# Moving three tasks off GpSimd in a fused decoder layer: the context add and the sum of squares to TensorE, the even products to VectorE

## The chip, the cores and the metric

One core of one Trainium2 chip. The metric is the device time of one launch in microseconds (us); lower is better. Engines are TensorE (PE, its weight loads PEld), VectorE (DVE), ScalarE (ACT), GpSimd (POOL) and SyncE (SP, which issues most transfers).

## The reference

x and ctx are 16 sequences of 256 rows by 512 columns, in float32. Three blocks follow each other, each with a residual:

```
x = x + rec(layernorm(x))         # r = silu(x Wr), f = sigmoid(x Wf), c = silu(x Wc)
                                  # h_t = f_t h_{t-1} + (1 - f_t) c_t along the 256 rows
                                  # rec = (r * rmsnorm(h) * scale) Wo
x = ctx + xattn(layernorm(x), ctx) + x    # theta, phi, g projections, softmax, layernorm over
                                  # a whole sequence, relu, out projection + bias, + ctx
x = x + ffn(layernorm(x))         # layernorm, product with a ternary matrix, bias
```

The scan for h is an associative scan: a tree up over pairs of rows, and down again. rmsnorm needs the sum over 512 columns of h squared.

## The kernel before, in words

Two sequences make a pair, eight pairs in all. The work is a software pipeline written out by hand: every engine has its own program, and semaphores alone order them. After a first pass (weights are loaded and split into a high and a low part, and pair 0 is scanned and mixed), a loop turn i runs `back(i, 0)` and `back(i, 1)`, here the first and the second half of a turn, and then `finish(i)`. There are seven turns (six in a loop and one after it), and last two halves without gates, here the tail. A half does attention and ffn of one sequence of the pair before; between its steps TensorE computes gate products of pair i as fills (`FILLS`, counts written by hand), VectorE and GpSimd scan. `finish` ends the scan of pair i (`mix` on VectorE) and multiplies by Wo (`mix_out` on TensorE), which I call the mix.

float32 products are made of three fp32r products: high by high, low by high, high by low. The tiles `cz_hi` and `cz_lo` hold the context split in this way, `ch` and `cl` are their halves, `W[0..4]` are PSUM banks.

What the change touches:
- `ctx_plus` (L530 to 535): GpSimd adds `res` to `cx` for a whole half (128x1024), and VectorE's `residual_2` (L1432) waits for that (`cx_done`) and adds the product in W[1], W[2] and the bias.
- `even_g` (L450 to 454): GpSimd multiplies `gs`, (f - 1) of the even rows, by c of the even rows. ScalarE makes (f - 1) in `gate_f` (L660). Four per pair: two before `norm_t`, one between `norm_c` and `fin_sum`, one after `fin_sum`; all are used in `even_join` at the mix.
- `sum_sq` (L510 to 515): GpSimd adds four tiles of squares (128x512) that ScalarE made (L675) into one; TensorE then sums over partitions with four products of one column (L938), between the first and the second part of the mix product.
- GpSimd also does the top levels of the scan (`top`, `top_back`, L479 to L498 and 355, 357), small powers (L443), `fin_sum` (L550), one `ctx_low` and the first `rh_lo` (L591). VectorE has the levels below, softmax row work (L1365, L1373), the low parts, and at the mix L1249, L1257, L1262 and L1267.
- SP loads the next context into `cx` when `residual_2` has read it (`load_ctx`).

Of the kernel before, what the change touches and what calls it, by code (L numbers as in the profile page):

```python
# [48 lines left out]
def build(nc, x, ctx_in, wr, wf, wc, wo, ln_scale, theta_w, theta_b, phi_w, phi_b, g_w, g_b,  # L49
# [22 lines left out]
    with stack:  # L72
# [7 lines left out]
        ident = sb("ident", [P, P])  # L80
# [109 lines left out]
        f_less_done = sem("f_less_done")  # L190
# [21 lines left out]
        hsq_done = sem("hsq_done")  # L212
# [20 lines left out]
        cx_done = sem("cx_done")  # L233
# [134 lines left out]
        def _(sp):  # L368
# [12 lines left out]
            def load_ctx(n):  # L381
                need(sp, x2_done, n * ST)
                sp.dma_start(cx[:, :, :], ctx_rows[:, bass.ds(n * ST, ST), :]).then_inc(ctx_here, 16)
# [48 lines left out]
        def _(pool):  # L432
# [4 lines left out]
            pool.affine_select(out=ident[:, :], in_=ident[:, :], compare_op=ALU.not_equal, fill=1.0,  # L437
# [11 lines left out]

            def even_g(t, e):  # L450

                pool.wait_ge(f_less_done, t * KT + (e + 1))
                pool.wait_ge(c_done, t * KT + (e + 1))
                pool.tensor_tensor(gs[:, e, :], gs[:, e, :], cs[:, e, 0:D:2], ALU.mult).then_inc(g0_done, 1)  # L454
# [55 lines left out]
            def sum_sq(t):  # L510

                for e in range(1, KT):
                    pool.wait_ge(sq_done, t * KT + (e + 1))
                    need(pool, hsq_done, t * (KT - 1) + (e - 1))
                    pool.tensor_tensor(fs[:, 0, :], fs[:, 0, :], fs[:, e, :], ALU.add).then_inc(hsq_done, 1)

# [13 lines left out]

            def ctx_plus(n, b):
                pool.wait_ge(ctx_lo_done, n * ST + ST)
                pool.wait_ge(x1_done, n * ST + ST)
                pool.tensor_tensor(cx[:, :, :], cx[:, :, :], res[:, b * ST:(b + 1) * ST, :], ALU.add)\
                    .then_inc(cx_done, 1)
# [17 lines left out]
            def back(i, b, gates, load_next):  # L553

                n = i * 2 + (b - 2)
                if b == 1:
                    ctx_low(n, 0)
                if gates and b == 1:
                    up_product_f(pool, i, 1)
                    up_join(pool, i, 1)  # L560
                if b == 0 and load_next:
                    norm_x(i + 1)
                ctx_plus(n, b)
                if gates and b == 0:
                    even_g(i, 0)
                    even_g(i, 1)
                if gates and b == 1:
                    top(i, TOP, TOP + 2)
                norm_t(n)
                if gates and b == 1:  # L570
                    top(i, TOP + 2, LEVELS)
                    top_back(i)
                if gates and b == 0:
                    for e in range(2):
                        up0_product_c(i, e)
                        up0_product_f(i, e)
                    up0_product_c(i, 2)
                    up0_product_f(i, 2)
                norm_c(n)
                if gates and b == 0:  # L580
                    even_g(i, 2)
                fin_sum(n, b)
                if gates and b == 0:
                    up0_product_c(i, 3)
                    up0_product_f(i, 3)
                    even_g(i, 3)

            def finish(t):

                pool.wait_ge(rh_hi_done, t * KT + 1)  # L590
                pool.tensor_tensor(rh_lo[:, 0, :], r2[:, 0, :], f32(rh_hi[:, 0, :]), ALU.subtract)\  # L591
                    .then_inc(rh_lo0_done, 1)
                sum_sq(t)
                norm_m(t)
                for s in range(ST):
                    ctx_low(t * 2, s)
                norm_b(t * 2, 0)
                norm_b(t * 2 + 1, 1)
# [7 lines left out]
            for e in range(KT):  # L606
                even_g(0, e)
# [18 lines left out]
        def _(act):  # L626
# [28 lines left out]
            def gate_f(t, e):  # L655
                need(act, hsq_mm, t)
                need(act, down0_h, t * KT)
                gate(t, F, e, fs, tf_done)
                act.wait_ge(tf_done, t * KT + (e + 1))
                act.activation(gs[:, e, :], fs[:, e, 0:D:2], ACT.Copy, bias=-0.5, scale=0.5).then_inc(f_less_done, 1)  # L660
                act.wait_ge(f_less_done, t * KT + (e + 1))
                act.activation(fs[:, e, :], fs[:, e, :], ACT.Copy, bias=0.5, scale=0.5).then_inc(f_done, 1)
# [207 lines left out]
        def _(pe):  # L870
# [58 lines left out]
            def mix_out(t, next_x):  # L929
# [6 lines left out]
                pe.wait_ge(hsq_done, t * (KT - 1) + (KT - 1))  # L936
                for q in range(QT):
                    mm = pe.matmul(W[4][:, q:q + 1], fs[:, 0, q * P:(q + 1) * P], avg[:, 0:1], start=True, stop=True)  # L938
# [97 lines left out]

            def attn_out(n):
                cuts = [slice(o * P, (o + 1) * P) for o in range(ST)]
                pe.wait_ge(relu_hi_done, n + 1)
                for o, cut in enumerate(cuts):  # L1040
                    pe.matmul(W[1 + o][:, :], pj_hi[:, 3, cut], th_hi[:, :], start=True, stop=False)
# [78 lines left out]
            def back(i, b, with_gates):  # L1120
# [22 lines left out]
                mean_over(n)  # L1143
                fill(fills[5])
# [26 lines left out]
        def _(dve):  # L1171
# [41 lines left out]
            def up0_left(t, e):  # L1213
# [5 lines left out]
                   .then_inc(up0_g, 1)  # L1219

# [211 lines left out]
            def residual_2(n, b):  # L1432
                dve.wait_ge(cx_done, n + 1)
                for o in range(ST):
                    dve.wait_ge(out_mm, n * ST + (o + 1))
                    dve.scalar_tensor_tensor(out=res[:, b * ST + o, :], in0=W[1 + o][:, :],
                                             scalar=out_bc[:, o:o + 1], in1=cx[:, o, :],
# [236 lines left out]
```

## Time and profile before

| | before |
|---|---|
| median of 3 runs | 876.94 us (875.84 to 877.6) |
| profiled execution, span | 878.6 us (the page gives no other time of that execution) |
| TensorE matmul busy | 758.1 us, 86% |
| VectorE busy | 713.7 us, 81% |
| ScalarE / GpSimd busy | 423.4 us, 48% / 405.7 us, 46% |
| mean granted clock of TensorE | 0.964 |

Busy is a mean over the whole span. A turn takes about 102 us, and the engine that sets its pace changes within it. In the views below, "start us, us" are the start from the span's beginning and the duration; a bracket at the end of a row is the idle time of that engine ahead of the instruction and who ended it. Clock is the share of 2.4 GHz that was granted.

### The profile page before, as it was taken

To read this page: it belongs to the slowest core of one execution; us is meant where nothing else is said; L and a number is where in the kernel's file an instruction comes from. 1 tells how busy PE (TensorE), PEld (TensorE's weight loads), DVE (VectorE), ACT (ScalarE), POOL (GpSimd) and SP (SyncE) were. 2 spreads that over 40 slices of the span, in tenths; PEclk is the share of its full clock that TensorE was granted. 3 is DMA by queue.
4 is the path that set the end of the run, shared out by engine and by line. 5 is a ranking of instruction groups with operands and counts; after the bars stand their busy time and mean duration, and the time that the engine had idled before them with its cause. 6 is when DMAs were issued, how large, how long until landed. Compare 5 with 4: busy or idle time off the path is not lost.

```text
span 878.6 us, 11319 instructions
## 1 busy us (share of the span) xinstructions
PE 758.1 (86%) x3392; PEld 586.5 (67%) x3392; DVE 713.7 (81%) x1359; ACT 423.4 (48%) x837; POOL 405.7 (46%) x494
## 2 busy tenths in 40 slices
PE   3968998789986998879987899869988799878986
PEld 3845876578764786558764787647865587646775
DVE  5885879887899779897798878997798957987765
ACT  4442666156633566326661566335663266414541
POOL 0355336652647417462356526474174623565131
PEclk9987999989999999989999899999999899998999
DMA  7401101020101202011010201012020100111010
GB/s 249 158 23 50 49 24 49 26 94 1 46 25 48 72 0 72 24 48 48 24 48 25 94 0 47 25 48 72 0 72 24 48 1 25 48 32 41 0 49 25
DMA packets 22998, 40.65 MB, mean 46 GB/s; under 512 B 2880, under 2 KB 3520, under 8 KB 22976
## 3 DMA queue, kind: packets, MB, share of 16 engines
q1 hardware_dynamic: 21216, 40.37, 13.5%
q10 hardware_dynamic: 1760, 0.01, 0.1%
q8 instruction: 11, 0.18, 0.1%
q14 instruction: 11, 0.09, 0.0%
HBM read 31.99 MB, written 8.39 MB: 46 GB/s over the span
## 4 chain that ended last, share of the span: by engine, by line
PE 39%; DVE 30%; issue 14%; POOL 14%; DMA 1%; ACT 1%; DVEq 0%; POOLq 0%; ACTq 0%
PE z L901 6%; PE z L905 6%; PE z L902 6%; POOL fin L550 3%; PE work L924 2%; DVE cs L1234 2%; DVE cs L357 2%; DVE prob L1373 2%; PE work L917 2%; DVE tt L355 2%; DVE r L1262 2%; PE work L918 2%; DVE pt_lo L1267 2%; DVE cs L1226 2%; POOL tt L483 2%
## 5 line engine op out<-in xcount | busy, mean ns | idle before, releaser
L443 POOL TENSOR_TENSOR per_row<-per_row,minus_half 128x2 f32<-128x2 f32 (+1 forms) x48 | 38.6, 804 | 136.7 <-DVE per_row L1306 61.6
L917 PE MATMUL work<-wo_hi,pt_hi 128*128 128x512 f32 x128 | 64.1, 501 | 31.1 <-ACT pt_hi L678 31.1
L454 POOL TENSOR_TENSOR gs<-gs,cs 128x256 f32<-128x256 f32 x32 | 31.2, 978 | 89.8 <-DVE cs L1204 89.8
L918 PE MATMUL work<-wo_lo,pt_hi 128*128 128x512 f32 x128 | 60.2, 470 | 0.0
L737 ACT ACTIVATE prob<-work,per_row 128x512 f32<-128x512 f32 x64 | 43.2, 687 | 34.8 <-DVE per_row L1365 34.8
L917 PEld LDWEIGHTS work<-wo_hi,pt_hi 128*128 128x128 f32 x128 | 30.3, 237 | 43.0 <-ACT pt_hi L678 33.4
L901 PE MATMUL z<-xt_hi,wr_hi 128*128 128x512 f32 x128 | 53.0, 414 | 3.1 <-DVE r L1204 2.1
L924 PE MATMUL work<-wo_hi,pt_lo 128*128 128x512 f32 x128 | 47.4, 434 | 7.2 <-DVE pt_lo L1267 5.7
L747 ACT ACTIVATE th_hi<-gt 128x512 fp32r<-128x512 f32 x16 | 10.1, 631 | 89.5 <-DVE gt L1424 89.5
L1394 DVE TENSOR_TENSOR pt_lo<-work,pt_hi 128x512 fp32r<-128x512 f32 x64 | 41.5, 683 | 13.9 <-ACT pt_hi L743 13.9
L901 PE MATMUL z<-xt_hi,wf_hi 128*128 128x512 f32 x128 | 51.8, 405 | 0.3 <-DVE xt_lo L1198 0.3
L901 PE MATMUL z<-xt_hi,wc_hi 128*128 128x512 f32 x128 | 51.6, 403 | 0.0
L462 POOL TENSOR_TENSOR tt<-fs,cs 128x256 f32<-128x256 f32 x32 | 35.0, 1094 | 33.9 <-DVE cs L1204 23.0
L905 PE MATMUL z<-xt_lo,wf_hi 128*128 128x512 f32 x128 | 50.4, 394 | 0.0
L905 PE MATMUL z<-xt_lo,wc_hi 128*128 128x512 f32 x128 | 50.4, 394 | 0.0
L905 PE MATMUL z<-xt_lo,wr_hi 128*128 128x512 f32 x128 | 50.4, 394 | 0.0
L902 PE MATMUL z<-xt_hi,wc_lo 128*128 128x512 f32 x128 | 50.3, 393 | 0.0
L902 PE MATMUL z<-xt_hi,wr_lo 128*128 128x512 f32 x128 | 50.3, 393 | 0.0
L902 PE MATMUL z<-xt_hi,wf_lo 128*128 128x512 f32 x128 | 50.2, 393 | 0.0
L675 ACT ACTIVATE fs<-cs 128x512 f32<-128x512 f32 x32 | 19.9, 622 | 62.2 <-DVE cs L1257 62.2
L550 POOL TENSOR_TENSOR fin<-res,bias_bc 128x512 f32<-128x512 f32 x32 | 47.9, 1517 | 0.0
L743 ACT ACTIVATE pt_hi<-work 128x512 fp32r<-128x512 f32 x64 | 33.1, 603 | 23.6 <-PE work L1014 23.6
(195 smaller groups left out, 2405.2 us busy)
## 6 DMA issues: line engine op xcount, KB each, us to landing
x_in<-in_x_dram SPq DMA_DIRECT2D x8, 1024.0 KB, 5.3
res<-in_x_dram SPq DMA_DIRECT2D x16, 512.0 KB, 3.4
cx<-in_ctx_dram SPq DMA_DIRECT2D x16, 512.0 KB, 3.5
out_dram<-fin SPq DMA_DIRECT2D x16, 512.0 KB, 2.8
prob<-in_L_attn_Wf_dram SPq DMA_DIRECT2D x1, 1024.0 KB, 9.5
res<-in_L_attn_Wr_dram SPq DMA_DIRECT2D x1, 1024.0 KB, 13.5
prob<-in_L_ffn_weight_dram SPq DMA_DIRECT2D x1, 1024.0 KB, 5.3
res<-in_L_attn_Wo_dram SPq DMA_DIRECT2D x1, 1024.0 KB, 5.3
```

Source lines behind the costliest of these rows:

```text
L443: pool.tensor_tensor(out_ap, in_ap, minus_half[:, 0:width], ALU.pow).then_inc(done, 1)
L462: pool.tensor_tensor(product, fb, ca, ALU.mult).then_inc(up0_t, 1)
L550: pool.tensor_tensor(fin[:, s, :], res[:, b * ST + s, :], bias_bc[:, :], ALU.add)\
L737: act.activation(prob[:, k, :], SC[k][:, :], ACT.Exp, bias=nmax[:, k:k + 1], accum_out=rsum[:, k:k + 1]).then_inc(exp_done, 1)
L743: act.activation(pt_hi[:, k, :], W[k][:, :], ACT.Copy).then_inc(pt_hi_done, 1)
L901: pe.matmul(bank[:, :], w_hi[m][:, k, cut], xt_hi[:, k, :], start=(k == 0), stop=False)
L902: pe.matmul(bank[:, :], w_lo[m][:, k, cut], xt_hi[:, k, :], start=False, stop=False)
L905: mm = pe.matmul(bank[:, :], w_hi[m][:, k, cut], xt_lo[:, k, :], start=False, stop=(k == KT - 1))
L917: pe.matmul(Y[q][:, :], rh_hi[:, k, cut], wo_hi[:, k, :], start=(k == 0), stop=False)
L918: pe.matmul(Y[q][:, :], rh_hi[:, k, cut], wo_lo[:, k, :], start=False, stop=False)
L924: mm = pe.matmul(Y[q][:, :], rh_lo[:, k - 1, q * P:(q + 1) * P], wo_hi[:, k - 1, :], start=False, stop=(k == KT))
L1394: dve.tensor_tensor(pt_lo[:, k, :], W[k][:, :], f32(pt_hi[:, k, :]), ALU.subtract)\
```

## The change

The context add, the even products and the sum of squares are no longer GpSimd's. TensorE adds the split context into W[1] and W[2] with the identity as the stationary side (four products of 512 columns a half, right behind `mean_over`), so that the attention output accumulates on it, and `residual_2` adds `res` in its place. TensorE also takes the sum over the four tiles of squares, 16 products of one column in place of 4. VectorE makes (f - 1) c of the even rows in one instruction behind the one that does the odd rows; ScalarE's copy of (f - 1) is gone. The load of the next context waits for `ctx_lo_done` in place of `x2_done`.

```diff
-        ident = sb("ident", [P, P])
+        ident_r = sb("ident", [P, P], F32R)
+        ident = f32(ident_r[:, :])
...
             def load_ctx(n):
-                need(sp, x2_done, n * ST)
+                need(sp, ctx_lo_done, n * ST)
...
-            def even_g(t, e):
-                pool.wait_ge(f_less_done, t * KT + (e + 1))
-                pool.wait_ge(c_done, t * KT + (e + 1))
-                pool.tensor_tensor(gs[:, e, :], gs[:, e, :], cs[:, e, 0:D:2], ALU.mult).then_inc(g0_done, 1)
...
-            def sum_sq(t):
-                for e in range(1, KT):
-                    pool.wait_ge(sq_done, t * KT + (e + 1))
-                    need(pool, hsq_done, t * (KT - 1) + (e - 1))
-                    pool.tensor_tensor(fs[:, 0, :], fs[:, 0, :], fs[:, e, :], ALU.add).then_inc(hsq_done, 1)
...
-            def ctx_plus(n, b):
-                pool.wait_ge(ctx_lo_done, n * ST + ST)
-                pool.wait_ge(x1_done, n * ST + ST)
-                pool.tensor_tensor(cx[:, :, :], cx[:, :, :], res[:, b * ST:(b + 1) * ST, :], ALU.add)\
-                    .then_inc(cx_done, 1)
...
-                act.activation(gs[:, e, :], fs[:, e, 0:D:2], ACT.Copy, bias=-0.5, scale=0.5).then_inc(f_less_done, 1)
-                act.wait_ge(f_less_done, t * KT + (e + 1))
...
-                pe.wait_ge(hsq_done, t * (KT - 1) + (KT - 1))
+                pe.wait_ge(sq_done, t * KT + KT)
                 for q in range(QT):
-                    mm = pe.matmul(W[4][:, q:q + 1], fs[:, 0, q * P:(q + 1) * P], avg[:, 0:1], start=True, stop=True)
+                    for e in range(KT):
+                        mm = pe.matmul(W[4][:, q:q + 1], fs[:, e, q * P:(q + 1) * P], avg[:, 0:1], start=(e == 0),
+                                       stop=(e == KT - 1))
...
+            def add_ctx(n):
+                for o in range(ST):
+                    pe.matmul(W[1 + o][:, :], ident_r[:, :], ch[o], start=True, stop=False)
+                    pe.matmul(W[1 + o][:, :], ident_r[:, :], cl[o], start=False, stop=False)
...
-                    pe.matmul(W[1 + o][:, :], pj_hi[:, 3, cut], th_hi[:, :], start=True, stop=False)
+                    pe.matmul(W[1 + o][:, :], pj_hi[:, 3, cut], th_hi[:, :], start=False, stop=False)
...
                 mean_over(n)
+                add_ctx(n)
                 fill(fills[5])
...
                    .then_inc(up0_g, 1)
+                dve.scalar_tensor_tensor(out=gs[:, e, :], in0=fs[:, e, 0:D:2], scalar=-1.0, in1=cs[:, e, 0:D:2],
+                                         op0=ALU.add, op1=ALU.mult).then_inc(g0_done, 1)
...
-                dve.wait_ge(cx_done, n + 1)
...
-                                             scalar=out_bc[:, o:o + 1], in1=cx[:, o, :],
+                                             scalar=out_bc[:, o:o + 1], in1=res[:, b * ST + o, :],
```

The order of the instructions at the three places that matter most. A row is line, operation, output and inputs (`out<-moving,stationary` for TensorE), size, and what it waits for. TensorE in the second half of a turn, from the gate fill ahead of the mean (L1031) to the second moment (L1035), before:

```order
L901 MATMUL z<-xt_hi,wr_hi 128x512
L902 MATMUL z<-xt_hi,wr_lo 128x512
L905 MATMUL z<-xt_lo,wr_hi 128x512
L1031 MATMUL work<-t_s,avg 128x1 [waits t_mean_done]
L901 MATMUL z<-xt_hi,wr_hi 128x512
L902 MATMUL z<-xt_hi,wr_lo 128x512
L905 MATMUL z<-xt_lo,wr_hi 128x512
L1035 MATMUL work<-t_s,avg 128x1 [waits t_sec_done]
```

And now, where the lines have other numbers (the mean is L1000, the second moment L1004):

```order
L1000 MATMUL work<-t_s,avg 128x1 [waits t_mean_done]
L1008 MATMUL work<-cz_hi,ident 128x512
L1009 MATMUL work<-cz_lo,ident 128x512
L1008 MATMUL work<-cz_hi,ident 128x512
L1009 MATMUL work<-cz_lo,ident 128x512
L868 MATMUL z<-xt_hi,wr_hi 128x512
L869 MATMUL z<-xt_hi,wr_lo 128x512
L872 MATMUL z<-xt_lo,wr_hi 128x512
L1004 MATMUL work<-t_s,avg 128x1 [waits t_sec_done]
```

Four products of 512 columns stand between the mean and the second moment that were not there. TensorE in the mix, from the last low products of the first part to the second part, before:

```order
L924 MATMUL work<-wo_hi,pt_lo 128x512 [waits rh_lo_done]
L924 MATMUL work<-wo_hi,pt_lo 128x512
L938 MATMUL work<-avg,fs 128x1 [waits hsq_done]
L938 MATMUL work<-avg,fs 128x1 x3
L917 MATMUL work<-wo_hi,pt_hi 128x512 [waits rh_hi_done,x3_done]
L918 MATMUL work<-wo_lo,pt_hi 128x512
```

And now:

```order
L891 MATMUL work<-wo_hi,pt_lo 128x512 [waits rh_lo_done]
L891 MATMUL work<-wo_hi,pt_lo 128x512
L906 MATMUL work<-avg,fs 128x1 [waits sq_done]
L906 MATMUL work<-avg,fs 128x1 x15
L884 MATMUL work<-wo_hi,pt_hi 128x512 [waits rh_hi_done,x3_done]
L885 MATMUL work<-wo_lo,pt_hi 128x512
```

Sixteen products of one column in place of four, and the wait is for ScalarE's squares in place of GpSimd's sum. GpSimd around the end of the first half, before:

```order
L443 TENSOR_TENSOR per_row<-per_row,minus_half 128x2 [waits x3_done,c_ve_done]
L454 TENSOR_TENSOR gs<-gs,cs 128x256 [waits c_done,f_less_done]
L41 REGISTER_ALU [waits x2_done]
L550 TENSOR_TENSOR fin<-res,bias_bc 128x512 [waits stored]
L550 TENSOR_TENSOR fin<-res,bias_bc 128x512
L459 REGISTER_ALU
L462 TENSOR_TENSOR tt<-fs,cs 128x256 [waits fx_lo_done,c_done,f_done]
L469 TENSOR_TENSOR fs<-fs 128x256 [waits up0_g,up0_t]
L454 TENSOR_TENSOR gs<-gs,cs 128x256 [waits c_done,f_less_done]
```

And now:

```order
L441 TENSOR_TENSOR per_row<-per_row,minus_half 128x2 [waits x3_done]
L526 REGISTER_ALU
L41 REGISTER_ALU [waits x2_done]
L529 TENSOR_TENSOR fin<-res,bias_bc 128x512 [waits stored]
L529 TENSOR_TENSOR fin<-res,bias_bc 128x512
L451 REGISTER_ALU
L454 TENSOR_TENSOR tt<-fs,cs 128x256 [waits fx_lo_done,c_done,f_done]
L461 TENSOR_TENSOR fs<-fs 128x256 [waits up0_g,up0_t]
```

The two even products are gone from both sides of `fin_sum`.

## Rows read from the trace of the kernel before

**Rows 1.** Stretches of the third turn: length, busy us by engine, clock, DMA share, GB/s.
```profile
290.20:330.90 40.70, 40.70 (x197) 33.35 (x198) 30.37 (x69) 25.44 (x52) 12.52 (x12) 1.00 0.11 39
...
377.80:381.95 4.15, 0.38 (x2) 0.00 (x0) 4.12 (x8) 1.31 (x3) 0.45 (x1) 1.00 0.43 126
```
**Rows 2.** Chain that ended last: the second residual of the first half, five turns.
```profile
330.74 1.43 DVE res L1436 x4
...
434.22 1.43 DVE res L1436 x4
...
536.18 1.43 DVE res L1436 x4
...
638.18 1.43 DVE res L1436 x4
...
741.54 1.43 DVE res L1436 x4
```
**Rows 3.** Chain that ended last: the one-column products, and one 512-column product.
```profile
289.41 0.79 PE work L938 x8
...
304.65 0.23 PE z L901
```
**Rows 4.** Instructions of one line, ns min/median/max: L1262 (mix), L1218 (odd rows).
```profile
L1262 DVE TENSOR_TENSOR r<-r,cs x32: 680/685/1782, 72.6 to 796.0; 128x512 f32<-128x512 f32 x32
...
L1218 DVE SCALAR_TENSOR_TENSOR cs<-fs,cs x32: 411/426/1157, 26.1 to 749.1; 128x256 f32<-128x256 f32 x32
```
**Rows 5.** Timeline around the softmax of both halves, VectorE and TensorE.
```profile
315.18 0.86 DVE L1373 TENSOR_SCALAR prob<-prob,per_row 128x512 f32<-128x512 f32 x2
...
351.30 2.02 DVE L1373 TENSOR_SCALAR prob<-prob,per_row 128x512 f32<-128x512 f32 x2
...
354.56 1.97 PE L1014 MATMUL work<-ident,prob 128*128 128x128 f32 x16 [0.77 <-DVE prob L1373]
```
**Rows 6.** Timeline where the first half meets the second, GpSimd and VectorE.
```profile
337.25 0.75 POOL L454 TENSOR_TENSOR gs<-gs,cs 128x256 f32<-128x256 f32 x1
...
342.17 1.20 POOL L454 TENSOR_TENSOR gs<-gs,cs 128x256 f32<-128x256 f32 x1
...
343.75 1.97 DVE L319 TENSOR_TENSOR tt<-fs,cs 128x512 f32<-128x512 f32 x1
```
**Rows 7.** Timeline from the mean of the second half to the scan's way down.
```profile
362.49 0.38 PE L1031 MATMUL work<-t_s,avg 128*128 128x1 f32 x2 [0.53 <-DVE t_s L1404]
...
363.56 0.38 PE L1035 MATMUL work<-t_s,avg 128*128 128x1 f32 x2
...
364.39 0.56 POOL L443 TENSOR_TENSOR t_s<-t_s,minus_half 128x1 f32<-128x1 f32 x1
...
372.60 0.67 DVE L355 TENSOR_TENSOR tt<-fs,cs 128x248 f32<-128x248 f32 x1 [1.51 <-POOL cs L357]
```
**Rows 8.** Timeline of the mix in the third turn, GpSimd, VectorE and TensorE.
```profile
381.95 0.80 PE L917 MATMUL work<-wo_hi,pt_hi 128*128 128x512 f32 x1 [3.77 <-ACT pt_hi L678]
...
384.88 5.13 POOL L515 TENSOR_TENSOR fs<-fs 128x512 f32<-128x512 f32 x3
...
387.10 3.45 DVE L1267 TENSOR_TENSOR pt_lo<-r,pt_hi 128x512 fp32r<-128x512 f32 x2
...
390.61 0.74 PE L924 MATMUL work<-wo_hi,pt_lo 128*128 128x512 f32 x2 [0.95 <-DVE pt_lo L1267]
```
**Rows 9.** Granted clock around the mix of two turns (columns as in rows 1).
```profile
177.20:184.00 6.80, 5.96 (x14) 4.71 (x15) 6.80 (x11) 4.55 (x9) 5.79 (x3) 0.50 0.01 5
...
382.00:385.40 3.40, 3.40 (x8) 2.73 (x9) 3.40 (x8) 3.09 (x6) 3.40 (x2) 0.50 0.00 0
385.40:391.30 5.90, 4.54 (x19) 2.92 (x19) 5.90 (x6) 1.67 (x3) 4.31 (x3) 1.00 0.00 0
...
393.00:395.00 2.00, 2.00 (x7) 1.51 (x6) 1.38 (x4) 0.00 (x0) 2.00 (x3) 0.50 0.61 227
```
**Rows 10.** Timeline of the first pass: the four even products on GpSimd.
```profile
43.39 5.35 POOL L454 TENSOR_TENSOR gs<-gs,cs 128x256 f32<-128x256 f32 x4
```

More of the change, by code:

```diff
@@ L189, in build @@
         r_done = sem("r_done")
-        f_less_done = sem("f_less_done")
         f_done = sem("f_done")
@@ L211, in build @@
         sq_done = sem("sq_done")
-        hsq_done = sem("hsq_done")
         rh_done = sem("rh_done")
@@ L232, in build @@
         ctx_lo_done = sem("ctx_lo_done")
-        cx_done = sem("cx_done")
         g_mm = sem("g_mm")
@@ L436, in _ @@
             pool.wait_ge(ident_zero, 1)
-            pool.affine_select(out=ident[:, :], in_=ident[:, :], compare_op=ALU.not_equal, fill=1.0,
+            pool.affine_select(out=ident_r[:, :], in_=ident[:, :], compare_op=ALU.not_equal, fill=1.0,
                                base=0, pattern=[[-1, P]], channel_multiplier=1).then_inc(const_done, 1)
@@ L562, in back @@
                     norm_x(i + 1)
[L563 to L566, printed above, removed]
                 if gates and b == 1:
@@ L579, in back @@
                 norm_c(n)
-                if gates and b == 0:
-                    even_g(i, 2)
                 fin_sum(n, b)
@@ L585, in back @@
                     up0_product_f(i, 3)
-                    even_g(i, 3)
             def finish(t):
@@ L592, in finish @@
                     .then_inc(rh_lo0_done, 1)
-                sum_sq(t)
                 norm_m(t)
@@ L605, in _ @@
                 up0_product_f(0, e)
-            for e in range(KT):
-                even_g(0, e)
             top(0, TOP, LEVELS)
```

## The prediction

> **What bounds the kernel now.** I read the page's busy times first, then the chain of waits for the pace of a turn, then each stretch of one turn by itself, and the timeline where stretches meet. Busy shares alone say little: in the table above TensorE has 86% and VectorE 81%, so each has stretches of its own. In the third turn these are plain [rows 1]. From 290.20 to 330.90 TensorE is busy for 40.70 of 40.70 us at clock 1.00: whatever is added there is paid in full, whatever another engine saves there gains nothing. From 330.90 on VectorE and GpSimd set the pace, until TensorE stands still from 377.80 to 381.95 and then does the mix. The pace is read from the second residual of the first half [rows 2]: 434.22 - 330.74 = 103.48 us for one turn, 101.96 and 102.00 for the next two, 103.36 for the one after. These two are the only long ones of the seven, and their 1.5 us comes back below.
>
> **TensorE's additions, seven turns.** (a) The context costs four products of 512 columns a half. One takes 0.23 us in the chain [rows 3], so 4 x 0.233 = 0.93 us. In the first half they lie in the full stretch: **+0.93 a turn**. (b) The sum of squares: eight records (each product makes two) take 0.79 us, 0.10 each [rows 3]; 16 products make 32 records, so 24 x 0.10 = **+2.4 a turn**, in front of the second part of the mix, behind which comes the full stretch of the next turn. Nothing covers it.
> On the second price a rule of the Trainium skill speaks against the rows: TensorE: Matmul & The Clock Gate, section Back-to-back issue gap, puts a product of up to 64 columns at about 25 ns, which would make 24 records 0.6 us and the sum below smaller by 1.8 us a mix. The rows show 0.10 and each product here loads its own 128 columns of weights, so I take 0.10.
>
> **What GpSimd gives back.** Its work slows VectorE where both read SBUF: L1262 at the mix takes 0.685 us, and 1.78 at most, which are those beside a GpSimd add [rows 4]; two L1373 take 0.86 us in the first half and 2.02 in the second, where the context add ran just before and into them [rows 5].
> (c) In the first half the context add and the even products lie under TensorE's full stretch: 0. The even product ahead of `fin_sum` takes 0.75 us [rows 6]; in its place VectorE spends 0.35 on the new instruction ahead of the variance that releases both. And the new instruction behind `up0_left(3)` may wait for `fin_sum`, which VectorE waits for anyway. Together 0, with 0.3 either way.
> (d) Second half. The fourth even product (1.20 us, 342.17) is in front of `ctx_low`, and L319 pays 1.97 us beside that one [rows 6]; I take 0.5 earlier for the high part's low product (theta). L1373 gets 1.16 us back, of which TensorE, whose gate fills end 0.77 before the transposes could start [rows 5], passes on 0.77 and VectorE's own order about 1.0. So the mean (L1031) comes 1.5 us earlier. Then the four context products, 0.93 us, stand between the mean and the second moment L1035, now 1.07 apart with VectorE's answer ready just then [rows 7]: 0.9 later. GpSimd's small power at 364.39 waits for that, in the middle of the scan's top, and VectorE waits 1.51 us for the end of that top at 372.60 [rows 7]. So of 1.5 only **-0.6 a turn** arrives.
> (e) The mix. The adds of squares on GpSimd (5.13 us) run beside VectorE's L1262 and two L1267 (3.45) [rows 8]. At 0.685 each [rows 4] these give back 1.10 + 2.08 = 3.2 us, and the last low part is ready some 3.05 earlier. But TensorE gets its first high part at 381.95 [rows 8] and starts at half clock, 0.50 until 385.4 [rows 9]: 24 products, 8 of them at 0.43 and 16 at 0.233, end about 389.2 in place of 391.3, a gain of 2.1 and not 3.05, since TensorE has become the bound. In the first turn the half clock lasts twice as long, from 177.20 to 184.00 [rows 9], as in two others; there the same count gives 1.1; in the four short ones it gives 2.1 to 2.5. Mean over seven, (4 x 2.35 + 3 x 1.1) / 7: **-1.8 a turn**.
> Sum: 0.93 + 2.4 + 0 - 0.6 - 1.8 = +0.93 a turn, **+6.5** in seven.
>
> **The clock behind the squares.** In the first long turn the clock was 1.00 up to 391.3 and 0.50 from 393 to 395 [rows 9], that is 1.2 GHz in place of 2.4, after TensorE had waited 0.95 us for the last low part [rows 8] and done the one-column products. It then had dense work at half speed, and the turn lost 1.5 us [rows 2]. No row shows TensorE with nothing but one-column products for 3.2 us. The bounds are 0 (the clock does not fall behind them, and the wait ahead of them is gone) and 1.5 a mix, or 3.0 if the low clock lasts as long as it did from 177.20 [rows 9]; I take 1.5 in every mix, because both falls came behind a short wait and only 0.8 us of such products, and now there are 3.2 of them. Two of eight mixes pay it already, so **+9.0**.
>
> **First pass and tail.** In the first pass the four even products (5.35 us from 43.39 [rows 10]) run beside VectorE; four instructions of 0.35 come in their place, some of them in gaps: -0.8 (0 to -1.5). The squares add 2.4. **+1.6.** In the tail each half puts 0.93 between mean and second moment; in the first the wait for VectorE's answer hides all but 0.2, in the second five fills (`WARM`) hide that answer already: **+1.1.**
> ScalarE loses 32 copies; it is no bound: 0. The earlier context load and the wait of `residual_2` that goes: 0, neither ended a wait in the chain. The 32 new VectorE instructions take 0.42 us each, 1.16 at most beside GpSimd, by the same shape on the odd rows [rows 4].
>
> 6.5 + 9.0 + 1.6 + 1.1 = +18.2 on the profiled 878.6; the median of the runs, 876.94, is 1.7 less, and 876.94 + 18.2 = **895**.
>
> **Rivals.**
> - *The clock stays up* (0.20). One-column products alone do not bring it down, and since the 0.95 us wait ahead of them goes [rows 8], even the two falls go: 876.94 + 6.5 + 1.6 + 1.1 - 3.0 = 883. Against it: nearly half of that stretch was such products, not the wait.
> - *The relief reaches the end*, and the kernel gets faster (0.08). It decides where TensorE starts the mix: if the clock is up at its first product, TensorE is no longer the bound there and the whole 3.05 arrives; if the second moment is not on the way either, so does the 1.5. Then 0.93 + 2.4 - 1.5 - 3.05 = -1.2 a turn, -8.5 in seven, + 1.6 + 1.1 - 3.0: 868. For it: VectorE really is blocked there. Against it: the still stand from 377.80 to 381.95 [rows 1] has another cause, the scan's way down, and the change does not shorten it.
> - *The squares are nearly free* (0.03): their weight loads hide behind the products ahead, and the 24 records cost nothing in place of 2.4. From 883 this takes 8 x 2.4 = 19: 864. Against it: eight records in 0.79 us in the chain [rows 3]. The rule of the Trainium skill named above (TensorE: Matmul & The Clock Gate) would give most of it, 8 x 1.8, so 869.
> - *The low clock lasts twice as long* (0.09), because it falls before the squares end and they run at half speed too: 8 x 1.5 more, 907. For it: in the first turn the half clock ahead of the mix did last two such stretches [rows 9].
>
> **Numbers.** The forecast itself (889 to 901) has 0.60. The range that leaves out the two fast cases and most of the last one is **880 to 903**. What a measurement can tell from no change is about 0.2%, 1.75 us: faster 0.12 (two fast cases and a little of the 883 case), within it 0.04 (the low end of the 883 case), slower 0.84.
>
> **What would show it.** The one-column group has 256 records in place of 64, and its time in the chain is near 3.2 us a mix; the clock is 0.50 for some 3 us behind each; the turn is near 104 us in place of 102.4. VectorE's L1373 and the last L1267 are back at 0.45 and 0.69; the small power in the second half waits for the second moment. It is wrong if the clock behind the squares is 1.00, if the mix's first part ends more than 2.5 us earlier than now, or if the turn is under 102 us.

## The result, and the profile after

**902.93 us** (median of four runs, 902.49 to 905.99) against 877.27 before (875.84 to 879.14): **1.029 times the time before, 95% interval 1.028 to 1.031**, +25.7 us. It is slower, as forecast, and 8 us beyond the forecast of 895, 0.07 us inside the upper end of the range (903). The two profiled executions lie 22.1 us apart (spans 900.7 and 878.6); the working below is on these. That is a low figure for the pair: 900.7 is the shortest span of the changed kernel's four runs (up to 904.1), and 878.6 is longer than every other span of the kernel before on record (875.5 to 878.4).

From the page after: the first block's busy times, the chain's shares by engine, and from the costliest groups GpSimd's small power.

```profile
PE 799.7 (89%) x3648; PEld 634.2 (70%) x3648; DVE 682.5 (76%) x1391; ACT 408.7 (45%) x805; POOL 303.0 (34%) x422
...
PE 49%; DVE 27%; issue 12%; POOL 9%; ACT 2%; DMA 1%; DVEq 0%; POOLq 0%; ACTq 0%
...
L441 POOL TENSOR_TENSOR t_s<-t_s,minus_half 128x1 f32<-128x1 f32 x16 | 12.1, 757 | 192.1 <-DVE t_s L1396 192.1
```

VectorE and GpSimd did get less to do. Half of the chain is TensorE now. The small power (L441) waits for the second moment in every half, as the last part of the prediction said it would.

Instructions of one line, ns min/median/max, after: L1239 and L1244 are the lines that were L1262 and L1267 (mix: the product with r, and its low part), L1350 was L1373 (softmax).

```profile
L1239 DVE TENSOR_TENSOR r<-r,cs x32: 677/684/687, 72.7 to 814.4; 128x512 f32<-128x512 f32 x32
L1244 DVE TENSOR_TENSOR pt_lo<-r,pt_hi x24: 678/692/1587, 75.8 to 815.7; 128x512 fp32r<-128x512 f32 x24
L1350 DVE TENSOR_SCALAR prob<-prob,per_row x64: 468/484/491, 111.9 to 875.4; 128x512 f32<-128x512 f32 x64
```

The relief is real: the longest L1239 takes 0.687 us, where 1.782 stood before [rows 4], and no L1350 is above 0.49, where two together took 2.02 [rows 5]. It is not complete: the first L1244 of each mix runs beside GpSimd's own low part (L563) and still takes 1.17 us or more, 1.59 in the first pass.

Now the pace. The chain that ended last, after (start us, us, what): the one-column products of the squares (L906) and the second residual of the first half (L1412).

```profile
82.86 3.46 PE work L906 x32
...
292.52 3.79 PE work L906 x32
...
340.47 1.43 DVE res L1412 x4
...
398.10 3.57 PE work L906 x32
...
444.60 1.44 DVE res L1412 x4
...
494.82 0.79 PE work L884
...
503.16 3.47 PE work L906 x32
...
818.32 3.92 PE work L906 x32
```

The same chain of the kernel before at the squares of two mixes, and from its timeline the last group of one-column products.

```profile
85.62 0.79 PE work L938 x8
...
391.34 0.79 PE work L938 x8
```
```profile
801.83 0.95 PE L938 MATMUL work<-avg,fs 128*128 128x1 f32 x8
```

A turn falls into two stretches. From the start of the squares to the residual it took 330.74 - 289.41 = 41.33 us before [rows 2, 3]; after, 340.47 - 292.52 = 47.95 and, one turn on, 444.60 - 398.10 = 46.50. From the residual to the next squares it took 391.34 - 330.74 = 60.60 before; after, 398.10 - 340.47 = 57.63. So the change gains 3 us in the second stretch and loses 5.2 to 6.6 in the first, against a first stretch at full clock. Two of the seven before were 1.5 longer already, those that the prediction names. Over the seven turns the squares' start moves from 801.99 - 85.62 = 716.4 apart (the chain's start; the timeline shows a group of this kind 0.16 earlier) to 818.32 - 82.86 = 735.5: **+19.1**. The first pass gains 2.8 (82.86 against 85.62), and what lies behind the last squares loses 5.8 (82.4 against 76.6).

Where the first stretch has two lengths the clock has two lengths. Stretches after, around the squares of two mixes (columns as in rows 1).

```profile
292.60:295.60 3.00, 3.00 (x29) 3.00 (x28) 0.00 (x0) 0.00 (x0) 0.00 (x0) 0.98 0.47 175
295.60:302.40 6.80, 6.80 (x21) 5.53 (x21) 2.44 (x6) 0.00 (x0) 3.50 (x3) 0.50 0.00 0
```
```profile
398.10:401.20 3.10, 3.10 (x30) 3.10 (x30) 0.00 (x0) 0.00 (x0) 0.00 (x0) 1.00 0.45 169
401.20:404.80 3.60, 3.60 (x12) 2.92 (x12) 1.76 (x6) 0.00 (x0) 2.85 (x3) 0.53 0.00 0
404.80:408.00 3.20, 3.20 (x24) 2.88 (x23) 1.55 (x3) 1.50 (x3) 0.66 (x1) 1.00 0.00 0
```

TensorE is busy throughout, and behind (or in) the squares its clock goes from 1.00 to 0.50, from 2.4 to 1.2 GHz. The half clock follows in all eight mixes: for about 3.4 us in three, for about 6.8 in five. In the five long ones it fell 0.8 to 1.6 us before the squares ended (in the first view near 295.5, with squares to 296.3); in the three short ones it fell 0.35 us before their end (401.3 and 401.7 in the second view) or behind it.

### The profile page after: what moved, and what is told of

Read it like the earlier page. It is cut to its first block, busy times and chain, and to the rows that moved or that the text cites. A ratio compares the mean times of both kernels' runs of the same rounds, so it can differ in the third digit from the quotient of the medians.

```text
span 900.7 us, 11678 instructions
## 1 busy us (share of the span) xinstructions
PE 799.7 (89%) x3648; PEld 634.2 (70%) x3648; DVE 682.5 (76%) x1391; ACT 408.7 (45%) x805; POOL 303.0 (34%) x422
## 4 chain that ended last, share of the span: by engine, by line
PE 49%; DVE 27%; issue 12%; POOL 9%; ACT 2%; DMA 1%; DVEq 0%; POOLq 0%; ACTq 0%
PE z L868 6%; PE z L869 5%; PE z L872 5%; PE work L884 5%; PE work L885 4%; PE work L891 4%; PE work L906 3%; DVE cs L355 2%; DVE cs L1203 2%; DVE tt L353 2%; DVE cs L1211 2%; POOL tt L475 1%; PE z L847 1%; DVE cz_lo L1437 1%; PE work L983 1%
## 5 line engine op out<-in xcount | busy, mean ns | idle before, releaser
L441 POOL TENSOR_TENSOR per_row<-per_row,minus_half 128x2 f32<-128x2 f32 (+1 forms) x48 | 38.6, 805 | 199.0 <-DVE per_row L1283 73.2
L884 PE MATMUL work<-wo_hi,pt_hi 128*128 128x512 f32 x128 | 67.2, 525 | 29.6 <-ACT pt_hi L645 29.6
L441 POOL TENSOR_TENSOR t_s<-t_s,minus_half 128x1 f32<-128x1 f32 x16 | 12.1, 757 | 192.1 <-DVE t_s L1396 192.1
L885 PE MATMUL work<-wo_lo,pt_hi 128*128 128x512 f32 x128 | 63.9, 499 | 0.0
L884 PEld LDWEIGHTS work<-wo_hi,pt_hi 128*128 128x128 f32 x128 | 32.4, 253 | 40.3 <-ACT pt_hi L645 29.4
L612 ACT ACTIVATE xt_hi<-z 128x512 fp32r<-128x512 f32 x24 | 13.2, 588 | 79.3 <-PE z L847 79.3
```

Of the source, the lines that this page charges most:

```text
L441: pool.tensor_tensor(out_ap, in_ap, minus_half[:, 0:width], ALU.pow).then_inc(done, 1)
L884: pe.matmul(Y[q][:, :], rh_hi[:, k, cut], wo_hi[:, k, :], start=(k == 0), stop=False)
L885: pe.matmul(Y[q][:, :], rh_hi[:, k, cut], wo_lo[:, k, :], start=False, stop=False)
```

## The experiments

Theory A, as it came out of this: the 24 extra records and the half clock behind them carry the loss; the context products cost what they take in the first half, and in the second put off the scan's top. The rivals put the loss on the context products, on VectorE's added instructions, or give the clock no cost. Each kernel is compared with the kernel before on the same chip (878.7 to 879.8 us there; the changed kernel was not run again beside them, and its ratio puts it at 904 to 906).

| run | us | ratio to before | 95% interval |
|---|---|---|---|
| e1 squares back | 880.32 | 1.001 | 1.000 to 1.003 |
| e2 context back | 899.60 | 1.024 | 1.021 to 1.027 |
| e3 even products back | 905.72 | 1.031 | 1.029 to 1.032 |
| e4 squares in the first part | 932.35 | 1.059 | 1.057 to 1.062 |
| e5 e1, context later | 871.18 | 0.991 | 0.989 to 0.993 |
| e6 squares in four runs | 892.97 | 1.018 | 1.015 to 1.021 |
| e7 squares of one record | 873.32 | 0.995 | 0.993 to 0.997 |
| e8 dense work ahead of the mix | 899.98 | 1.024 | 1.019 to 1.029 |
| e9 e7 with its constant | 873.66 | 0.994 | 0.993 to 0.996 |
| e10 e9, context later | 863.51 | 0.982 | 0.980 to 0.984 |
| e11 e10, context split | 860.84 | **0.981** | 0.979 to 0.983 |
| e12 e6, context later and split | 893.01 | 1.016 | 1.014 to 1.017 |

**Undoing one part at a time.** e1 has GpSimd's three adds of squares again:

```diff
-                for q in range(QT):
-                    for e in range(KT):
-                        mm = pe.matmul(W[4][:, q:q + 1], fs[:, e, q * P:(q + 1) * P], avg[:, 0:1], start=(e == 0), ...
+                for q in range(QT):
+                    mm = pe.matmul(W[4][:, q:q + 1], fs[:, 0, q * P:(q + 1) * P], avg[:, 0:1], start=True, stop=True)
...
+                    pool.tensor_tensor(fs[:, 0, :], fs[:, 0, :], fs[:, e, :], ALU.add).then_inc(hsq_done, 1)
```

> The changed kernel with the sum of squares given back to GpSimd (three adds, then four one-column products); the context products and VectorE's even products stay. Theory A (the 24 extra one-column records, 2.7 us a mix, and the half clock behind them, 1.45 us a mix, carry the loss, and the relief of VectorE at the mix is worth 1.9): 903 - 8 x (2.7 + 1.45 - 1.9) = 885, squares 0.8 us a mix in the chain, granted clock of the span back near 0.964. Rival B (the context products carry the loss, the clock costs nothing that is on the path): 903 - 8 x (2.7 - 1.9) = 897 or above.

880.32 us: with the squares the whole loss goes, their relief of VectorE at the mix counted in, and what the context and the even products gain and lose cancels. The chain of e1 (L914 are the one-column products, L1419 the second residual):

```profile
288.09 0.79 PE work L914 x8
...
330.35 1.43 DVE res L1419 x4
...
390.10 0.79 PE work L914 x8
```

From squares to residual 42.26, **0.93 more than the 41.33 before: the four context products** (0.70 to 0.94 in the five turns in which the clock stays up in both kernels). From there to the next squares 59.75, 0.85 less than before. It came 5 us under theory A's number, which had the half clock at its short length in every mix.

e2 gives the context back to GpSimd (`add_ctx` out, `ctx_plus` and its wait in), e3 the even products, with ScalarE's copy of (f - 1):

```diff
-                dve.scalar_tensor_tensor(out=gs[:, e, :], in0=fs[:, e, 0:D:2], scalar=-1.0, in1=cs[:, e, 0:D:2],
-                                         op0=ALU.add, op1=ALU.mult).then_inc(g0_done, 1)
+                pool.tensor_tensor(gs[:, e, :], gs[:, e, :], cs[:, e, 0:D:2], ALU.mult).then_inc(g0_done, 1)
```

> The changed kernel with the context added by GpSimd again; squares on TensorE and even products on VectorE stay. Theory A: TensorE's full first half gets 0.93 us a turn back; in the second half the 0.9 between mean and second moment goes, and about 1.0 of it is lost again because VectorE's softmax instructions run beside the GpSimd add: 903 - 7 x 0.93 - 1 = 895 to 897. Rival B (the context products and the wait for the second moment that they put off are the main loss): 885 or less. Rival C (what the four products cost is all given back in the second half): 901 to 903.

> The changed kernel with the even half of (f - 1) c made by ScalarE and GpSimd again; context and squares on TensorE stay. Theory A: nothing in the first half, 0.5 us a turn lost at the start of the second, 0.8 lost in the first pass: 903 + 7 x 0.5 + 0.8 = 907. Rival D (the added VectorE instructions are a loss where VectorE sets the pace): 900 or less.

e2: 899.60, some 6 us under the changed kernel, as A had it and far from rival B's 885. Not all of that is the context's: behind the squares of e2 the half clock is a long one in three mixes, in the changed kernel in five, and in the first pass there is none. The 0.93 rests on e1. e3: 905.72, the changed kernel's place. In the total the even products show in neither direction, neither A's +4 nor rival D's gain. In the trace they do:

```profile
340.38 1.43 DVE res L1427 x4
...
391.21 0.80 PE work L901
...
399.73 3.46 PE work L923 x32
```

From the residual to the mix e3 takes 391.21 - 340.38 = 50.83, the changed kernel 390.69 - 340.47 = 50.22: 0.6 a turn lost, near A's 0.5. The clock hides it. The first part of the mix is 1.1 longer in e3 (8.52 against 7.41), where the half clock ahead of it lasts 6.8 us; behind the squares the half clock is a short one in all seven later mixes, falls there after the squares have ended, and gives most of the loss back.

**What the squares cost: records, or the clock?** e4 and e6 keep every product and spread them. In e4 each four stand behind the mix products of their row block, in the first part:

```diff
-            def mix_part(t, tiles):
+            def mix_part(t, tiles, between=None):
...
+                    if between is not None and k < KT:
+                        squares(t, k)
```

> The changed kernel with the same 16 one-column products a mix, but each four of them right behind the mix products of the same row block, not all in one go between the first and the second part. Theory A (a run of nothing but one-column products is what the clock falls behind): the clock stays 1.00 behind the first part, and 1.45 us a mix comes back; the records cost what they cost: 903 - 11.6 = 891, and down to 880 if the records hide in TensorE's waits for the next row block. Rival E (the fall of the clock has another cause, the products of the mix or the transposes behind them, or costs nothing on the path): 900 to 903, half clock behind the first part as now.

932.35: A was wrong, and by sign. A stretch of the first part in e4, and its one-column products in the chain:

```profile
408.00:412.00 4.00, 4.00 (x15) 3.52 (x14) 1.93 (x3) 0.93 (x2) 0.00 (x0) 0.50 0.29 109
```
```profile
405.19 1.50 PE work L880 x8
```

The clock, already at 0.50 from the standstill ahead of the mix, did not come up before the first part was over; eight records took 1.50 us there instead of 0.79. So the place matters: e4 put them where the clock had yet to rise. e6 spreads them where it has risen, in four runs of eight between the dense products of the second part:

```diff
+                    if q0 is not None and k in (1, 2, 3):
+                        squares(t, k)
...
+                squares(t, 0)
```

> The changed kernel with the 16 one-column products in four runs of four (eight records), the first where they all are now, the other three between the 512-column products of the second part of the mix. Theory A (it takes a run of 3.5 us of nothing but one-column products to bring the clock down): no half clock behind them, 18 us of 903 back, 885 to 889. Rival E (after e4: records thin out the dense products, in short runs too): half clock through the second part and behind it as in the changed kernel, 900 to 910.

892.97, some 11 us under the changed kernel with the same number of records. The stretch of the squares in e6 and the one behind it:

```profile
290.00:296.20 6.20, 6.20 (x45) 5.69 (x44) 0.00 (x0) 0.00 (x0) 0.00 (x0) 1.00 0.23 85
296.20:303.00 6.80, 6.80 (x38) 5.37 (x37) 4.56 (x12) 3.69 (x8) 4.23 (x4) 1.00 0.47 154
```

No half clock followed in any of the eight mixes. This separates the two costs: the records are still there, and without the half clock behind them some 11 us are gone. It is under A's 14 to 18; the sums come 2 us later here, and where the rest went was not tried.

e7 halves the records, and with them the run: the squares are written as fp32r, so that a product is one record.

```diff
-                    act.activation(fs[:, e, :], cs[:, e, :], ACT.Square).then_inc(sq_done, 1)
+                    act.activation(sq_r[e][:, :], cs[:, e, :], ACT.Square).then_inc(sq_done, 1)
...
-                        mm = pe.matmul(W[4][:, q:q + 1], fs[:, e, q * P:(q + 1) * P], avg[:, 0:1], start=(e == 0),
+                        mm = pe.matmul(W[4][:, 2 * q:2 * q + 2], sq_r[e][:, q * P:(q + 1) * P], avg_r[:, 0:2], start=(e == 0),
```

> The changed kernel with the squares written as fp32r into four idle 512-column tiles (theta's and phi's high and low), so that each of the 16 products makes one record and not two (its moving operand has two equal columns); the mean of squares is then of rounded squares. Theory A (a record costs its weight load, 0.10): 1.7 us a mix in place of 3.5, 903 - 8 x 1.75 = 889, with the half clock behind them as now; 871 if it stays up behind the shorter run. Rival F (the time goes with the products and not with the records, or an fp32r load costs twice as much): 903.

> e7 with the constant tile of 1/128 filled rightly (in e7 it held zeros, so every mean over it was zero). Theory A (16 records cost half of 32, and a run of 1.7 us does not bring the clock down): as e7, 871 to 875, no half clock behind the squares. Rival H (e7's clock and pace came from its zeros): 880 or more, half clock behind some of the runs.

873.32 with e7's constant tile at zero, and with the constant right in e9 873.66: **the change with this one edit is faster than the kernel before** by 0.6%. The chain of e9 (L909 are the one-column products, L1415 the second residual), and the stretch between them:

```profile
285.63 1.68 PE work L909 x16
...
328.75 1.43 DVE res L1415 x4
```
```profile
285.63:328.75 43.12, 43.12 (x216) 35.81 (x216) 28.95 (x70) 23.88 (x48) 8.24 (x8) 1.00 0.13 42
```

Sixteen records take 1.68 us, 0.105 each, and the clock is 1.00 behind them, in this mix as in the other seven. The stretch now adds up: 41.33 + 0.93 (context) + (1.68 - 0.79) = 43.15 against 43.12.

**What the mix's first part is bound by.** e8 leaves the squares alone and fills TensorE's standstill ahead of the mix:

```diff
             def mix_out(t, next_x):
...
+                    pe.wait_ge(r_done, t * KT + 2)
+                    keep_warm(14)
```

> The changed kernel with 14 dense 512-column products into an idle bank, results unused, in TensorE's standstill ahead of every mix but the first (3.8 us in the second turn shown). Theory A (with GpSimd's adds gone TensorE at half clock is the bound of the mix's first part): first part at 1.00 clock, about 1.7 us a mix shorter where the low clock is 3.4 us long, 903 - 7 x 1.7 = 891; the half clock behind the squares stays. Rival G (VectorE's products and low parts are the bound there anyway, or the products are themselves in the way of the first part): 901 to 905.

899.98, with a wide interval, between the two theories. The products ahead of the first part in e8, one row of that part, and the part as a whole; last, where it starts in the changed kernel:

```profile
386.29 3.38 PE L899 MATMUL z<-xt_hi,wr_hi 128*128 128x512 f32 x14
...
393.24 0.73 PE L891 MATMUL work<-wo_hi,pt_lo 128*128 128x512 f32 x2 [0.77 <-POOL pt_lo L563]
```
```profile
390.20:397.20 7.00, 6.21 (x26) 4.56 (x27) 6.75 (x12) 4.84 (x9) 2.94 (x1) 1.00 0.00 0
```
```profile
390.69 0.50 PE L884 MATMUL work<-wo_hi,pt_hi 128*128 128x512 f32 x1 [3.79 <-ACT pt_hi L645]
```

At full clock the first part takes 7.0 us in place of the 7.4 of the changed kernel (390.69 to 398.10), not 5.7: TensorE now waits 0.77 for GpSimd's low part. So the half clock ahead of the mix costs 0.4 us where it is a short one, as here. In the one later mix of the changed kernel where it is a long one it costs 1.3 (503.16 - 494.82 = 8.34). Behind the squares the clock still falls in all seven of these mixes.

**The context products.** e5 is e1 with `add_ctx(n)` moved from ahead of `second_over(n)` to behind it.

```diff
-                add_ctx(n)
                 fill(fills[5])
                 second_over(n)
+                add_ctx(n)
```

> Squares back on GpSimd as in e1, and the four context products moved from between the mean and the second moment to behind the second moment, ahead of the output products. Theory A (in the second half they put off the second moment by 0.93, GpSimd's small power with it, and the scan's top behind that): about 0.9 us a turn less than e1, 880.3 - 7 x 0.9 = 874; the turn 101.0 in place of e1's 101.9. Rival (that wait is not on the path, or the products now put off the output products by as much): 879 to 881.

871.18, 0.9% under the kernel before, 8 us under e1 with each set against its own kernel before. From the residual to the squares e5 takes 386.76 - 328.15 = 58.61 in its chain, e1 59.75. The second half in the changed kernel, and the same place in e5 (there L1007 is the mean, L1011 the second moment, L1015 and L1016 the context, L442 the power, L354 VectorE's step behind the scan's top; e5's turn stands some 13 us earlier):

```profile
370.70 0.38 PE L1000 MATMUL work<-t_s,avg 128*128 128x1 f32 x2 [0.53 <-DVE t_s L1381]
370.94 0.48 PE L1008 MATMUL work<-cz_hi,ident 128*128 128x512 f32 x1
...
372.67 0.28 PE L1004 MATMUL work<-t_s,avg 128*128 128x1 f32 x2
...
373.22 0.55 POOL L441 TENSOR_TENSOR t_s<-t_s,minus_half 128x1 f32<-128x1 f32 x1 [0.57 <-DVE t_s L1396]
...
381.43 0.63 DVE L353 TENSOR_TENSOR tt<-fs,cs 128x248 f32<-128x248 f32 x1 [1.52 <-POOL cs L355]
```
```profile
357.92 0.38 PE L1007 MATMUL work<-t_s,avg 128*128 128x1 f32 x2 [0.59 <-DVE t_s L1388]
...
359.00 0.38 PE L1011 MATMUL work<-t_s,avg 128*128 128x1 f32 x2
359.24 0.48 PE L1015 MATMUL work<-cz_hi,ident 128*128 128x512 f32 x1
...
359.82 0.55 POOL L442 TENSOR_TENSOR t_s<-t_s,minus_half 128x1 f32<-128x1 f32 x1
...
368.03 0.68 DVE L354 TENSOR_TENSOR tt<-fs,cs 128x248 f32<-128x248 f32 x1 [1.51 <-POOL cs L356]
```

In the changed kernel GpSimd stands for 0.57 us in the middle of the scan's top; in e5 the power is there without a wait. VectorE waits 1.5 us for the end of that top in all three kernels; what changes is when it comes. From the mean to VectorE's step behind the top it took 372.60 - 362.49 = 10.11 us before [rows 7], 381.43 - 370.70 = 10.73 after, and 368.03 - 357.92 = 10.11 in e5. So the mechanism of the prediction's second half is shown, and it is worth 0.62 a turn where the prediction had 0.9. The other half of e5's 1.1 lies ahead of the mean (357.92 - 328.15 = 29.77 from the residual, 30.31 in e1); no run shows why.

The profiled execution of e5 is the longest of its four. In it the clock fell behind the squares in four of the eight mixes, though each has eight records only; the stretch right behind one of them:

```profile
387.40:390.80 3.40, 3.40 (x10) 2.72 (x10) 1.87 (x6) 0.00 (x0) 2.95 (x3) 0.50 0.41 154
```

From these squares to the residual it took 430.33 - 386.76 = 43.57 us, one turn earlier, with the clock up, 328.15 - 286.22 = 41.93.

**Putting the parts together.** e10 has both edits (fp32r squares, context behind the second moment), e11 also leaves the context of the first halves to GpSimd, and e12 does the same with e6's squares.

> e9 with the context products behind the second moment, as in e5. Theory A: e5 stood 8 us under e1 by this edit, so 873 - 8 = 865. Rival I (with the mix shorter, GpSimd's power and the top are no longer what VectorE waits for): 870 to 874.

> e10 with the context added by GpSimd again in the first halves only, where TensorE has no free time; in the second halves TensorE adds it, behind the second moment. Theory A (four products of 0.23 lie bare in TensorE's full stretch): 865 - 7 x 0.93 = 858.5. Rival J (GpSimd's add beside VectorE in the first half, or its later loads of the context, cost as much as the four products): 863 or more.

> The same split of the context, with the squares in fp32 as four runs of eight records between the mix's dense products (e6) in place of the fp32r ones. Theory A (the parts add up): 893 - 8 - 6.5 = 878; no half clock behind the squares. Rival (the sums of squares, now ready some 2 us later, hold up the next turn once the rest is shorter): 882 or more.

e10 came as expected, 863.51. **e11, 860.84, has the lowest median, 1.9% under the kernel before**, but its runs (860.25 to 864.08) overlap those of e10 (861.53 to 864.25): a gain on e10 is not shown, and the expected 6.5 is not there. In the third turn TensorE's full stretch is 325.13 - 282.59 = 42.54 us against 328.09 - 285.17 = 42.92, so 0.4 of the 0.93 comes back there, and the stretch behind it, to the next squares, is about as much longer (382.02 - 325.13 = 56.89 against 384.63 - 328.09 = 56.54). The cause is VectorE. While GpSimd adds the context, a VectorE instruction of 128x4 elements takes as long as that add, 0.16 in e10 without it, and the transposes of the softmax follow straight on VectorE's last scaling: the chain, and the two beside each other.

```profile
311.15 0.50 DVE prob L1363
...
311.69 1.97 PE work L995 x16
```
```profile
300.54 2.41 POOL L523 TENSOR_TENSOR cx<-cx,res 128x1024 f32<-128x1024 f32 x1
...
300.61 2.37 DVE L1180 SCALAR_TENSOR_TENSOR per_row<-a_mv,per_row 128x4 f32<-128x4 f32 x1 [1.21 <-POOL per_row L445]
```

With 0.93 us less to do there TensorE meets VectorE's pace, and the stretch is no longer its alone. e12 is a miss: 893.01, no gain on e6. Its waits show what took it, TensorE's longest wait of the first half of the third turn; then VectorE's 128x4 instruction in e12 and the same one in e6:

```profile
PE work L973 <- DVE ph_lo L1341: 1.1, 1, 1.1
```
```profile
314.51 2.36 DVE L1182 SCALAR_TENSOR_TENSOR per_row<-a_mv,per_row 128x4 f32<-128x4 f32 x1 [1.21 <-POOL per_row L442]
```
```profile
312.07 0.16 DVE L1172 SCALAR_TENSOR_TENSOR per_row<-a_mv,per_row 128x4 f32<-128x4 f32 x1 [1.21 <-POOL per_row L441]
```

The same stretch of e6 has no such wait. Beside GpSimd's add VectorE loses 2.2 us, and the projection's low part (`ph_lo`), which follows, is late for TensorE. Only the context's place differs between e12 and e6, so GpSimd's add costs here what it saves TensorE. In e11 the same add brings no such wait; the sums come earlier there, and how much that has to do with it was not tried.

## Why the prediction was right, and where its sizes were off

The sign and the order of the terms held; the sum of +18.2 measured +22.1 on the profiled executions. That the median lies inside the range by 0.07 us is luck: two of the four runs are above 903.

- **(a) Context, first half**, +0.93: measured 0.93 (e1).
- **(b) Squares**, 24 records at 0.10, +2.4: measured 3.46 - 0.79 = 2.67 a mix at full clock, 0.11 a record. The figure that was weighed against it (Trainium skill, TensorE: Matmul & The Clock Gate, section Back-to-back issue gap, about 25 ns) is given there for a product by itself, and the section says that such gaps come out too low where weight loads stand between the products. So it was no rival here, and the trace agrees: 0.108 each with two records a product, 0.105 with one (e9).
- **(c) First half otherwise, 0**: held to 0.2, as e1 leaves nothing but the 0.70 to 0.94 there.
- **(d) Second half, -0.6**: measured -0.85 (e1: 59.75 against 60.60). The mean came 1.5 earlier, as forecast: 370.70 - 340.47 = 30.23 behind the residual against 362.49 - 330.74 = 31.75 [rows 2, 7]. What was given back behind it was 0.62 and not 0.9.
- **(e) Mix, -1.8**: measured 57.63 - 59.75 = -2.1 in the turn shown. The reason held too. TensorE is busy from its first product at 390.69 to the squares, and VectorE's last low part is ready at 396.20, while TensorE takes up the last four low products at 397.00. Where the half clock ahead of the mix is a long one, the first part takes 8.34 and not 7.41; that was counted for three turns and came in one.
- **The clock behind the squares**, 1.5 in every mix: this is the term that was mis-sized. The low clock fell in all eight mixes, as forecast. But in five of them it lasted twice as long. In the turns shown, 46.50 - 41.33 - 0.93 - 2.67 = 1.6 us were lost to the short one and 47.95 - 41.33 - 0.93 - 2.67 = 3.0 to the long one. "I take 1.5 in every mix" took the short length everywhere; "the low clock lasts twice as long", priced as a rival by itself, came true in part of the mixes, and with the cause that it names: there the clock fell before the squares had ended. Seven turns measured +19.1 against the forecast's 14.0 (6.5, and 1.5 in five mixes that did not pay it before).
- **First pass and tail**: the first pass gained 2.8 up to its squares against 0.8 forecast. The even products gave nothing there (the mix starts at 74.15, before at 74.13); all of it is gained in the first mix, whose relief was counted for seven turns and forgotten here. But only 0.8 to 0.9 is that relief. In e2 and e8, whose first mix is at half clock as it was before, the first part takes 10.57 and 10.40 us, before 11.33. The rest is the clock of this one execution, which came up 8 us sooner than before; no run ties that to the change, so it counts as luck:

```profile
77.10:84.90 7.80, 6.30 (x15) 4.80 (x15) 2.74 (x3) 1.67 (x3) 5.93 (x4) 0.50 0.00 0
```
```profile
77.10:82.70 5.60, 4.30 (x18) 3.14 (x18) 2.77 (x3) 1.67 (x3) 1.71 (x1) 1.00 0.00 0
```

(The first is the kernel before, the second the changed one.) From the last squares to the end the loss is 5.8 against 2.4 + 1.5 + 1.1 = 5.0.

So -2.0 (first pass), +5.1 (turns) and +0.8 (end) make up the 3.9 between 18.2 and 22.1. The medians of the timed runs lie 3.6 further apart than the profiled executions, a long one of the kernel before and the shortest of the changed one, as said above. One long half clock in place of a short one is 1.4 us, so another mix of lengths could do that; no run shows it.

Of the rivals, *the clock stays up* is refuted for this kernel, and came true in e9, where the run of one-column products is half as long. *The relief reaches the end*: its premise, the clock up at TensorE's first product, was made true in e8, and 0.4 us more arrived, not the whole 3.05, since GpSimd's low part is what TensorE then waits for. *The squares are nearly free* is refuted by the chain.

## What to carry to other kernels

A product with one moving column costs its weight load (28 loads fill 3.00 of 3.00 us in the view from 292.60): before handing a reduction to TensorE, count records (fp32 makes two of a product, fp32r one) and look at what clock the dense work behind them is then done. Small work is dear where it runs just ahead of an engine's full stretch; the same products split between dense ones, or halved in records, gave back some 11 and 31 us here. And a term's place in the order counts: the context's four products, moved by 1 us, decided 8 us of the total (e1, e5). What a term saves one engine it can take from another: the context moved by half (e11) showed no gain beyond that.

## What the hardware showed that was not expected

TensorE's clock fell while TensorE was busy for 100% of the stretch, with one-column products and nothing else (292.60 to 295.60 above). The Trainium skill (TensorE: Matmul & The Clock Gate, section HAM oscillation — how this bites in real kernels) lays such falls to gaps in which the engine stands idle; here there was none, and filling the standstill ahead of the mix (e8) did not take them away. The same 32 records made no half clock where dense products stood between runs of eight (e6), and kept it at 0.50 where they were put among products that ran at 0.50 already (e4).

A long run of such products is not the only thing that the clock falls behind. How often it fell behind the squares, by what stood there (profiled executions):

| one-column records of a mix | kernels | falls in mixes |
|---|---|---|
| 32 in one go | after, e2, e3, e8 | 29 of 32 |
| 32 in four runs between dense products | e6, e12 | 0 of 16 |
| 16 in one go | e7, e9, e10, e11 | 0 of 32 |
| 8, behind a wait of TensorE for a low part (0.95 us in [rows 8]) | before, e1, e5 | 7 of 24 |

The three mixes without a fall in the first row are first passes. What sets the seven in the last row (2, 1 and 4) apart from the other seventeen was not tried.

Behind the squares the low clock came in two lengths, about 3.4 and 6.8 us, and ahead of the mix it does too, in the kernel before [rows 9] as in the others. Behind the squares the length goes with where it fell: in after, e2, e3 and e8 all long ones fell 0.8 us or more before the squares ended, all short ones later. No run moved the squares alone to test this; what decides the length ahead of the mix stays open.
